# Graph attention with a routed expert layer: VectorE's work list in single steps, routing tables moved into the last group, last stores awaited elsewhere

**Profile.** How to read it: one execution, slowest core, us unless ns; L and a number is a source line. 1 busy time by engine, 2 the same in 40 slices (tenths; PEclk the granted TensorE clock), 3 DMA queues, 4 the chain that set the end, 5 groups by cost and what they waited for, 6 DMA issues and landing times. The chain is left out here.

```text
span 1064.9 us, 21583 instructions
## 1 busy us (share of the span) xinstructions
PE 914.3 (86%) x6348; PEld 842.4 (79%) x6349; DVE 649.5 (61%) x1471; ACT 543.6 (51%) x926; POOL 474.8 (45%) x472
## 2 busy tenths in 40 slices
PE   3569888898789888998888189999999999999994
PEld 2348777687668777787777189999999999999994
DVE  2666566646564665656545379766666666666662
ACT  3466444644365444643443056666665666656661
POOL 2125423443244334443433169755454554545554
PEclk9899989988899898998999689999999999999998
DMA  6122622232223221121111563755555454554543
GB/s 215 58 68 86 223 101 71 82 106 72 69 70 105 72 82 61 62 81 48 60 66 52 152 209 61 115 91 96 84 92 88 82 95 84 94 87 81 95 64 40
DMA packets 85480, 96.41 MB, mean 91 GB/s; under 512 B 15280, under 2 KB 79024, under 8 KB 85296
## 3 DMA queue, kind: packets, MB, share of 16 engines
q1 hardware_dynamic: 58832, 59.74, 18.9%
q0 software_dynamic: 26592, 36.00, 18.7%
HBM read 48.63 MB, written 47.07 MB: 90 GB/s over the span
## 5 line engine op out<-in xcount | busy, mean ns | idle before, releaser
L1102 POOL DMA_INDIRECT out_rows<-y_sb,rows x142 | 226.0, 1592 | 187.6 <-DVE y_sb L1203 134.8
L375 POOL DMA_INDIRECT regions<-xn,scatter_row x128 | 131.5, 1028 | 190.9 <-DVEq L45 150.0
L1134 ACT ACTIVATE hid<-ps_H 128x512 f32<-128x512 f32 x142 | 85.0, 598 | 162.6 <-PE ps_H L1231 159.7
L1253 PE MATMUL ps_Y<-w_hi,hT_hi 128*128 x568 | 164.7, 290 | 1.8 <-DVE y_sb L1203 1.8
L1231 PE MATMUL ps_H<-xT_hi,up_hi 128*128 128x256 f32 x568 | 159.7, 281 | 3.0 <-DVE xT_lo L1188 3.0
L1171 DVE TENSOR_TENSOR hT_lo<-hid,hT_hi 128x512 fp32r<-128x512 f32 x142 | 109.0, 767 | 83.9 <-ACT hT_hi L1141 83.7
L1231 PE MATMUL ps_H<-xT_hi,up_lo 128*128 128x256 f32 x568 | 159.3, 280 | 0.0
L1231 PE MATMUL ps_H<-xT_lo,up_hi 128*128 128x256 f32 x568 | 159.0, 280 | 0.0
L1253 PE MATMUL ps_Y<-w_hi,hT_lo 128*128 x568 | 158.7, 279 | 0.0
L1253 PE MATMUL ps_Y<-w_lo,hT_hi 128*128 x568 | 158.7, 279 | 0.0
L589 PE MATMUL ps_D<-s_hi,hidT_h 128*128 128x256 f32 x256 | 90.3, 353 | 60.3 <-DVE x L825 54.7
(11 more groups left out here) (172 smaller groups left out, 2098.8 us busy)
## 6 DMA issues: line engine op xcount, KB each, us to landing
rows<-regions SPq DMA_DIRECT2D x71, 265.0 KB
x_sb<-in_x SPq DMA_DIRECT2D x16, 512.0 KB
x_again<-in_x SPq DMA_DIRECT2D x16, 512.0 KB
out_rows<-x SPq DMA_DIRECT2D x16, 512.0 KB
up_raw<-in_experts SPq DMA_DIRECT2D x8, 512.0 KB, 9.6
w_lo<-in_experts SPq DMA_DIRECT2D x7, 512.0 KB, 6.9
regions<-zero_rows SPq DMA_DIRECT2D x9, 265.0 KB, 3.7
out_rows<-y_sb,rows POOLq DMA_INDIRECT x142
```

Of the source, the lines that this page charges most:

```text
L375: pool.indirect_dma_start(out=regions, out_offset=bass.IndirectOffsetOnAxis(ap=scatter_row[:, par, c:c + 1], axis=0), in_=xn2[:, slot, c % ...
L1102: pool.indirect_dma_start(out=out, out_offset=bass.IndirectOffsetOnAxis(ap=rows[:, slot, t, D + E:DX].bitcast(U32), axis=0), in_=y_sb[:, s ...
L1134: act.activation(hid[:, ks], ps_H[:, ks], ACT.Silu).then_inc(S["silu_ready"], 1)
L1253: last = pe.matmul(ps_Y[:, t, 0:D], lhs[:, 1 - par, k, t * P:(t + 1) * P], rhs[:, bass.ds(base + k * D, D)], start=(n == 0), stop=(n == 3 ...
```

**Old kernel.**

| what | value |
|---|---|
| median of 3 runs | 1070.5 us (1069.16 to 1072.08) |
| the profiled execution: its own time, its span | 1066.63 us, 1064.9 us |
| mean granted TensorE clock | 0.939 |
| busy share of the span | PE 86%, DVE 61%, ACT 51%, POOL 45% |
| stretch 200 to 430 us (seven steps of part_a) | PE busy 195.50 us, DVE 137.79 us, ACT 111.01 us, POOL 85.61 us; clock 0.90 |
| stretch 592 to 615 us (between the parts) | PE busy 1.12 us, DVE 10.32 us; clock 0.54 |
| stretch 615 to 1065 us (part_b) | PE busy 431.93 us of 450; clock 0.98 |
| VectorE, mean of one | xT_l (split) 1.21 us; relu, x2 and out halves 0.68; bn_stats 0.42; each 128x256 operation of scores and choice 0.41 |
| the tables, 33 operations on VectorE | from 591.24 to 600.35 us |

**Computes.**

```
x = x + gat(layernorm(x), adj)          # per graph: softmax over masked leaky_relu(e_i + e_j), times Wh, elu
xf = layernorm(x)
logits = xf @ gate_w.T                  # 8 experts, the best 2 are taken, softmax over the 2
routed = sum over the 2: w * (silu(xf @ w1[e].T) @ w2[e].T)
shared = (silu(xf @ sg_gate.T) * (xf @ sg_up.T)) @ sg_down.T
x = x + routed + shared
```

**Modification.** VectorE's step list is reordered. Its former helper for layer-norm statistics and the choice of experts is split into stats1_of and choose(Z, n), six pieces that are set between softmax, relu, x2_half and out_half; the x split comes after the choice, and place runs as one piece. The routing tables become block_tables(n), seven pieces run among the hidden products of the last group. SyncE issues the pads one step later in its list (they wait for the first piece of the tables). The shared weights are split at step -1 and not 0. x2 and its store semaphores outlive part_a; GpSimd awaits the last stores in part_b, ahead of its first adds, where SyncE awaited them at the end of part_a.

```diff
+        x2 = keep("x2", [P, 4, GT, D])
+        stored = (sem("stored_even"), sem("stored_odd"))
...
-                if isinstance(i, int) and i == NG:
+                if isinstance(i, int) and i == NG + 1:
                     sp.wait_ge(S["pad_ready"], 1)
...
             sp.wait_ge(S["padded"], 16 * (E + 2))
-            for par in range(2):
-                sp.wait_ge(S["stored"][par], through(NG - 2 + par, par, 16))
...
-                if isinstance(i, int) and i == 0:
+                if isinstance(i, int) and i == -1:
                     act.wait_ge(s_loaded, 16)
...
+            def stats1_of(U, par):
+                cs = Chain(dve, S["c_stats1"], U * GT)
+                wait_if(dve, S["mv1_ready"], U)
+                dve.wait_ge(S["a_xin"][par], through(U, par, 16))
+                for t in range(GT):
+                    cs.step(dve.bn_stats(stats1[:, t], x_sb[:, par, t]))
+                cs.wait()
+                wait_if(dve, S["ln1_ready"], U - 1)
+                hold(dve, S["dve_held"])
+                for t in range(GT):
+                    last = dve.bn_aggr(mv1[:, par, t], stats1[:, t])
+                last.then_inc(S["mv1_ready"], 1)
+
+            def choose(Z, n):
+                ch = Chain(dve, S["c_rank"], Z * 9 + (0, 1, 2, 5, 6, 7)[n])
+                L = stash[:, ST_L:ST_L + GT * E].rearrange("p (t e) -> p t e", t=GT)
+                other = L.unsqueeze(2).to_broadcast([P, GT, E, E])
+                own = L.unsqueeze(3).to_broadcast([P, GT, E, E])
+                R = rank[:].rearrange("p t e -> p (t e)")
+                if n == 0:
                     wait_if(dve, S["c_pos"], Z * 9)
                     dve.wait_ge(S["logits_ready"], Z + 1)
                     ch.step(dve.tensor_copy(stash[:, ST_L:ST_L + GT * E], E_L))
+                    return
+                ch.wait()
+                if n == 1:
                     ch.step(dve.tensor_tensor(ge[:], other, own, ALU.is_ge))
                     ch.step(dve.tensor_tensor(gt[:], other, own, ALU.is_gt))
                     ch.step(dve.tensor_reduce(logit_max[:], L, AX.X, ALU.max))
+                elif n == 2:
                     ch.step(dve.tensor_tensor(ge[:], ge[:], lower_e[:].unsqueeze(1).to_broadcast([P, GT, E, E]), ALU.mult))
+                elif n == 3:
                     ch.step(dve.tensor_tensor(gt[:], gt[:], ge[:], ALU.max))
                     dve.tensor_tensor(logit_cen[:], L, logit_max[:].unsqueeze(2).to_broadcast([P, GT, E]),
                                       ALU.subtract).then_inc(S["lcen_ready"], 1)
+                elif n == 4:
                     ch.step(dve.tensor_reduce(rank[:], gt[:], AX.X, ALU.add))
+                else:
                     dve.tensor_scalar(chosen[:], R, 2.0, None, ALU.is_lt).then_inc(S["chosen_ready"], 1)
                     for s in range(2):
                         ch.step(dve.tensor_scalar(stash[:, ST_OH + s * GT * E:ST_OH + (s + 1) * GT * E], R, float(s), None, ALU.is_equal))
...
+            def block_tables(n):
+                if n == 0:
+                    do(dve.tensor_tensor(count[:], free_row[:], exp_base[:], ALU.subtract))
+                    dve.tensor_copy(pad_row[:], free_row[:]).then_inc(S["pad_ready"], 1)
+                    do(dve.tensor_scalar(count_i[:], count[:], float(BT - 1), None, ALU.add))
+                    do(dve.tensor_scalar(tiles_i[:], count_i[:], 8, None, ALU.logical_shift_right))
+                    do(dve.tensor_copy(tiles[:], tiles_i[:]))
+                    do(dve.tensor_copy(sums[:, 0], tiles_i[:]))
+                elif n == 1:
+                    for n, d in enumerate((1, 2, 4)):
+                        do(dve.tensor_copy(sums[:, n + 1, 0:d], sums[:, n, 0:d]))
+                        do(dve.tensor_tensor(sums[:, n + 1, d:E], sums[:, n, d:E], sums[:, n, 0:E - d], ALU.add))
+                elif n == 2:
+                    do(dve.tensor_tensor(first_tile[:], end_tile, tiles[:], ALU.subtract))
+                    do(dve.scalar_tensor_tensor(out=offset[:], in0=first_tile[:], scalar=-float(BT), in1=exp_base[:], op0=ALU.mult, op1=ALU.add))
+                    do(dve.tensor_copy(offset_step[:, 0:1], offset[:, 0:1]))
+                    do(dve.tensor_tensor(offset_step[:, 1:E], offset[:, 1:E], offset[:, 0:E - 1], ALU.subtract))
+                elif n == 3:
+                    do(dve.tensor_tensor(b[0], by_j(jrow[:]), by_e(first_tile[:]), ALU.is_ge))
+                    mid.step(dve.tensor_reduce(tab[:, 1], b[0], AX.X, ALU.add))
+                elif n == 4:
+                    mid.wait()
+                    do(dve.tensor_tensor(b[1], b[0], by_e(offset_step[:]), ALU.mult))
+                    do(dve.tensor_reduce(tab[:, 0], b[1], AX.X, ALU.add))
+                    do(dve.tensor_tensor(tab[:, 0], tab[:, 0], jrow_row[:], ALU.add))
+                elif n == 5:
+                    do(dve.tensor_scalar(tab[:, 2], jrow[:], end_tile[:, E - 1:E], None, ALU.is_lt))
+                    do(dve.scalar_tensor_tensor(out=tab[:, 3], in0=tab[:, 0], scalar=-float(E * REG), in1=tab[:, 2], op0=ALU.add, op1=ALU.mult))
+                    do(dve.tensor_scalar(tile_row[:], tab[:, 3], float(E * REG), None, ALU.add))
+                    do(dve.tensor_scalar(tile_exp[:], tab[:, 1], -1.0, float(WC), ALU.add, ALU.mult))
+                    do(dve.tensor_copy(tile_num[:], tab[:, 1]))
+                else:
+                    do(dve.scalar_tensor_tensor(out=fresh[:, 0], in0=tab[:, 1], scalar=-float(REG), in1=tab[:, 0], op0=ALU.mult, op1=ALU.add))
+                    do(dve.tensor_scalar(fresh[:, 1], fresh[:, 0], -float(REG), None, ALU.is_equal))
+                    do(dve.tensor_scalar(fresh[:, 2], jrow[:], end_tile[:, E - 1:E], None, ALU.is_ge))
+                    do(dve.tensor_tensor(fresh[:, 3], fresh[:, 1], fresh[:, 2], ALU.max))
+                    do(dve.scalar_tensor_tensor(out=fresh[:, 0], in0=fresh[:, 3], scalar=2.0 * ADD_INC, in1=landed[:], op0=ALU.mult, op1=ALU.add))
+                    do(dve.tensor_scalar(add_after[:], fresh[:, 0], -2.0 * ADD_INC, None, ALU.add))
...
                 if hasY:
                     scores(Y, 1 - par)
+                    softmax_step(Y, 1)
                 if hasZ:
-                    split_x(Z, par)
+                    choose(Z, 0)
                 if hasY:
-                    softmax_step(Y, 1)
+                    softmax_step(Y, 2)
+                if hasZ:
+                    choose(Z, 1)
                 if hasV:
                     relu(V, par, 0)
                 if hasY:
-                    softmax_step(Y, 2)
+                    softmax_step(Y, 3)
+                if hasZ:
+                    choose(Z, 2)
+                if hasR:
+                    out_half(R, (slot + 1) % 4, 0)
+                if hasY:
+                    softmax_step(Y, 4)
                 if hasV:
                     x2_half(V, slot, 0)
-                if hasY:
-                    softmax_step(Y, 3)
-                if hasU or hasZ:
-                    stats_and_choice(U, Z, 1 - par, hasU, hasZ)
-                if hasY:
-                    softmax_step(Y, 4)
-                if hasR:
-                    out_half(R, (slot + 1) % 4, 0)
+                if hasZ:
+                    choose(Z, 3)
                 if hasV:
                     relu(V, par, 1)
+                if hasZ:
+                    choose(Z, 4)
+                if hasV:
                     x2_half(V, slot, 1)
                 if hasZ:
-                    place(Z, par, zslot, 0)
+                    choose(Z, 5)
+                    split_x(Z, par)
                 if hasR:
                     out_half(R, (slot + 1) % 4, 1)
                 if hasZ:
+                    place(Z, par, zslot, 0)
                     place(Z, par, zslot, 1)
-                if hasY:
-                    softmax_out(Y)
-                if hasZ:
                     place(Z, par, zslot, 2)
                     place(Z, par, zslot, 3)
                     place(Z, par, zslot, 4)
+                if hasU:
+                    stats1_of(U, 1 - par)
+                if hasY:
+                    softmax_out(Y)
+                if isinstance(i, int) and i == -1:
+                    for m in range(3):
+                        split_shared(m)
+                if hasZ:
                     hidden(Z, 0)
+                if last_step:
+                    block_tables(0)
                 if hasV:
                     stats2_of(V, par, slot)
                 if hasZ:
                     hid_low(Z, 0)
+                if last_step:
+                    block_tables(1)
...
+                if last_step:
+                    block_tables(6)
 
             rounds(dve, body)
-
-
-            ch = Chain(dve, S["c_mid"], 0)
...
             split_down(0)
+            for par in range(2):
+                pool.wait_ge(stored[par], through(NG - 2 + par, par, 16))
             for j in range(-1, 4):
                 body(j, j % 8)
```

(77 more changed lines are left out.)

**After the run.** The kernel now needs 6.6% less time.

The changed kernel took 998.4 us (996.17 to 1001.59) beside 1069.8 us for the kernel before, a ratio of 0.9336 (95% interval 0.9302 to 0.937): 71 us faster. The profiled execution took 996.17 us with a span of 994.5 us. VectorE (1471 instructions), ScalarE (926) and GpSimd (472) run as many instructions as before, and VectorE's busy time even rose, from 649.5 to 663.6 us; what went is idle time and slow time of TensorE.

The account below looks back on a forecast made before the run. TensorE was taken to set the first part's step, held up once per group by VectorE's late eviction of the single PSUM buffer. 1070.5 - 67 (steps) - 14 (between the parts) = 989.5 us; forecast 988 us, range 970 to 1012.

Parts of the forecast that it names:

- The main cause: First part: TensorE waits about 4 us a step for VectorE's late out_half eviction, plus 2.1 us of slow-clock products.
- Where the eviction would land: VectorE's step list: eviction behind about ten short operations, ending at 314.5, when TensorE is just through its other products.
- The step term: First part's steps: net gain of 4.8 us per step, times 14 steps, 67 us.
- the longer wait for relu: TensorE in each step of the first part: some 0.3 us more wait for relu, set against the gain.
- The delay at the first hidden product: Each step: some 0.7 us lost for hidden(0), which now comes behind stats1_of and softmax_out.
- The strongest counter-case: VectorE's whole list holds TensorE, 6 us per step given back, tables delay last products: about 1072 us; slower 0.02.
- The gain between the parts: Between the parts: earlier pads and later-awaited stores, less the tables' delay, net 14 us.
- The gap: From VectorE's last eviction to the second part's row loads: 18.4 us, of which about 1 us is left.
- what the tables do among the last hidden products: Last group's hidden products: the tables (9 us) now sit between them and may push them 3 us.
- The split of the shared weights: Shared weights' split, moved to step -1: its effect is taken as zero.

**Why the prediction was right, and which of its terms were off.**

**The main cause, said and shown.** The prediction said that TensorE sets the step and loses about 6 us in each, 4.0 waiting for VectorE to evict the first half of the down product from its only PSUM buffer and 2.1 in slow products behind the wait, because VectorE came to that eviction only behind the x split, the statistics and the choice of experts. That was right, but for the x split. With this one eviction moved in front of the softmax's row maximum, the statistics and the choice in the kernel before, still behind the x split, and nothing else changed, the time fell from 1070.2 to 1002.2 us, 68 us of the 71 that the full change gained. With it put back behind the choice and the x split in the changed kernel, the time was 1070.2 us again, and TensorE waited 50.9 us for it (54.7 before, 2.4 with the full change). Where the eviction would land was right too: it was expected to end 4.3 us behind the start of VectorE's first operation of the step (310.22 and 314.5), and it ended 5.3 us behind it (285.06 and 290.34), 1.0 us of which is that first operation made longer, as told below.

**Wait and clock.** Each step of VectorE begins with the mask of a group, the operation that turns adj into a float mask. Over the 11 steps between the masks of groups 4 and 15 these are TensorE's two longest kinds of wait. Before:

```profile
PE ps_D L589 <- DVE x L825: 42.8, 11, 4.0
PE ps_Z L551 <- DVE relu_x L809: 6.4, 11, 2.8
```

After:

```profile
PE ps_Z L550 <- DVE relu_x L797: 18.6, 11, 3.1
PE ps_U L563 <- DVE hidT L827: 4.9, 9, 0.8
```

42.8 us of waiting for the eviction (ps_D) went, 12.2 came back at relu (VectorE's relu_x, which frees ps_Z) and 4.9 at hidden (VectorE's product hidT, which frees ps_U): 25.7 us. The stretch got 46.6 us shorter. The other 21 us are clock. The windows over TensorE for these 11 steps (length, busy time and instructions, granted clock), before and then after:

```profile
102.70:477.70 375.00, 323.52 (x1823) 0.92 0.27 89
```

```profile
104.30:432.80 328.50, 302.34 (x1813) 0.99 0.30 102
```

TensorE was busy 21.2 us less with the same products (some ten records are missing from one trace). In one step of each the second half of the down product took 5.3 us at a granted clock of 0.50 and takes 3.2 at 1.00, and 2.1 us times 11 would be 23 us; the 5 us behind the wait had 0.50 or 0.51 in seven of the steps, 0.66 in three and 0.67 in one, whose wait was 2.8 us and not 4.0. The prediction named the clock of the whole stretch, 0.90; the slow products themselves ran at 0.50, and the 2.1 us, taken from their times, were right. So a third of what the wait had cost was not in the column of waits.

**The step term was somewhat too large.** 4.8 us a step and 67 us in all were predicted; it was 4.2 us a step, and 61.8 us from the mask of group 4 to the last group's hidden products, less 1.6 us lost at the start. The mis-sized term is the longer wait for relu, predicted at 0.3 us a step: it grew from 0.36 us in a steady step of the old trace to 1.69 in one of the new, by 1.3, and by 1.1 in the mean of the 11 steps. The delay at the first hidden product was predicted at 0.7 us; it was 0.67 in the step shown and 0.45 in the mean. About 1.0 us of the relu wait is the mask. It stretched from 0.29 us to between 1.31 and 1.39 in 9 of the 12 masks from 104.32 to 432.77, because GpSimd's cast of xn2T (1.05 us) now runs at the same time, which the prediction did not foresee; in the old kernel it ended about 2 us before the mask began (308.3 and 310.22). With the cast moved ahead of GpSimd's last three scatters the mask took 0.29 us, TensorE's wait for relu was 0.58 us in a steady step, 0.2 above the old 0.36 and so near the 0.3 predicted, and the ratio to the kernel before fell from 0.9336 to 0.9234, 11 us.

The Trainium skill, "SBUF — State Buffer", section "Who interferes with whom", states that VectorE and GpSimd share a pair of SBUF ports, that a tensor_scalar of VectorE can take both, and that whoever issues first holds them for its whole instruction while the other is blocked and not slowed in proportion. By that rule a mask blocked by a cast of 1.05 us takes, as an estimate, up to 1.05 and its own 0.29, 1.34 us. The trace agrees in the size, with 1.31 to 1.39; it does not bear out the order, since the mask's recorded start was the earlier one, by 0.10 to 0.19 us, and the mask was the one stretched.

That the two now meet comes from the new order of VectorE's list and not from shorter steps. With only the eviction moved, in steps of 28.7 us, the cast ended at 305.37 and the mask began at 305.99, and none was stretched; with the whole new list and the eviction put back, in steps of 34.9 us, 9 of the same 12 masks took 1.32 to 1.40 us. The trace suggests how: the new list puts the layer-norm statistics behind the placing of the rows, GpSimd is idle for 13.06 us until they come (9.90 before), and only then go its layer norm, its scatters and the cast. No run moved the statistics alone, so this last step is not shown.

**The rest of the new list costs about 7 us.** The strongest counter-case was that the list as a whole holds TensorE and gives the step back. It did not give it back, but it was not free: a kernel with only the early eviction and the new order between the two parts took 989.9 us, ratio 0.9272 (0.9242 to 0.9302), about 7 us less than the full change at 0.9336 (0.9302 to 0.937); the two intervals just touch. The collision of mask and cast is absent there and is enough to account for it: with the whole list and the cast moved out of the way the ratio was 0.9234 (0.9207 to 0.9261). Those two intervals overlap, so the runs do not say whether the finer list without the collision gains a little or nothing.

**The gain between the parts was smaller than said.** Between the last eviction and the second part's first row load, 18.4 us were to become about 1, and the routing tables, now worked out among the last group's hidden products, were to push these by 3. Net 14 us were predicted, 9.9 us came by the traces, and this part of the change alone, in the kernel before, gained 8 us (ratio 0.9926, 0.9902 to 0.995). The gap was sized nearly right: 18.4 us became 2.4. The mis-sized term is what the tables do among the last hidden products: 3 us predicted, 6.1 measured (16.3 us from the first hidden product to the last eviction, then 22.4). Hidden products came 3.5 to 4.4 us apart instead of 2.7, which is 3.5 us in all, about the sum that was predicted. The rest lies behind them: TensorE waited 2.6 us for the last low half of the hidden values (hidT_l; 1.15 before) and then ran the last down product at a lower clock. Windows over TensorE, first before, then after (last down half, third column the clock):

```profile
587.40:590.60 3.20, 3.14 (x24) 1.00 0.00 0
```

```profile
531.50:536.50 5.00, 4.94 (x24) 0.58 0.06 15
```

With the tables behind the last step again, but the pads still early, the stretch from the first hidden product to the first row load was 26.4 us against 25.5. So by the traces the gain came from the early pads and the later wait for the stores, which no run took apart; moving the tables gave about 1 us of it. The whole time with the tables late was 3 to 8 us above the full change's, and whether the other 2 to 7 us come from them is open; most of what the profiled runs differ by lies in the second part, which took 454.9 us with the full change, 458.6 with the tables late, and 458.4 with only the cast moved.

**The split of the shared weights** was taken as zero. The traces show 1.6 us lost up to the mask of group 4 (102.74, then 104.32), but that is within what this stretch varies by: it took 102.39 us with the tables late, a kernel that does the same up to there, and 105.37 and 105.57 in the two kernels with the new order between the parts and the split at its old step. No run isolated the split, and nothing here shows that it costs or gains.

**The sum and the forecast.** The terms were added up to 989.5 us, and 988 was forecast; nothing stated accounts for the 1.5 us between them. Of the 81 us in the sum 71 came. By the traces, 70.4 us in all, 5.2 us were missed in the steps (67 and 61.8), 4.1 between the parts (14 and 9.9) and 1.6 at the start. That the step term came so close is in part luck: with the cast moved, and so without the unforeseen collision, the steps gained 5.1 us each and 74 in all (319.1 us for the 11 steps, where the kernel before took 375.0), more than the 67 predicted, and the collision took that back and more.

**What to carry to other kernels.**

Where one PSUM buffer is shared by two halves, look for the eviction's place in the evicting engine's list before touching anything else: the eviction's place alone carried 68 of 71 us here. Price a wait of TensorE with the granted clock of the stretch behind it, since 4.0 us of wait brought 2.1 us of slow products. When an engine's list is reordered, look again for pairs of VectorE and GpSimd operations that now meet: here it cost 11 us, and it came with the order and not with the shorter step.

**What the runs showed of the hardware.**

- A VectorE tensor_scalar of 128x256 (int32 in, float32 out) took 0.29 us alone and 1.31 to 1.39 us beside a GpSimd cast of 1.05 us; its recorded start was 0.10 to 0.19 us ahead of the cast's, and still it was VectorE's operation that was stretched. In each of these cases GpSimd was issuing a scatter as the mask began (284.28 to 285.24 beside the mask at 285.06), so whether that, too, held the mask is open.
- TensorE's clock fell behind the wait for the eviction in all 11 steady steps: over the next 5 us it was 0.50 or 0.51 in seven and 0.66 in three, all behind waits of 4.0 us, and 0.67 in one, behind 2.8 us. In the changed kernel it was 0.60 behind a wait of 2.61 us in the last group and 0.58 behind the next, of 0.85 us, while waits of 1.7 us, and one of 2.55 us at 482.65, left it at 1.00. So the runs give no single length of wait from which it falls.
